# Row-maxima products as pairs of 64-row products, and the causal mask added by VectorE

## The diff under test

In the loop, the two maxima pieces of a slot are both put ahead of the slot's scores, and are issued as two products of 64 rows each: the first piece by rows 0 to 63 (`QS`, high half of the queries), the second by rows 64 to 127 (`QD`, a new tile with the same high half there). Only the high half of the queries enters the maxima there. Before the loop, the pieces remain products of 128 rows. The mask products of the maxima are gone everywhere; on diagonal pieces VectorE adds the mask `WM` and takes the maximum in one instruction. `QD` is filled by two more copies for each head. The semaphore counts follow.

```diff
-STACKED = 128
+STACKED = 160
+FIRST_STACKED = 128
+LATE_STACKED = 96
+LOW_STACKED = 64
...
-    for (e, p), place in zip(pieces(w), (first, second)):
-        place.append(("max", p, e))
+    first += [("max", p, e) for e, p in pieces(w)]
...
+        QD = sb("QD", [P, 2, S], F16)
...
-        MK = sb("MK", [P, 2, P], BF16)
+        MK = sb("MK", [P, P], BF16)
+        WM = sb("WM", [P, CH])
...
                 for at, of in STACKS[slot]:
                     sp.dma_start(QS[at:at + HD // 2, slot, :], SG[of:of + HD // 2, 0, :]).then_inc(stacked[slot], 16)
                     sp.dma_start(QS[HD + at:HD + at + HD // 2, slot, :], SG[of:of + HD // 2, 1, :]).then_inc(stacked[slot], 16)
+                    sp.dma_start(QD[HD + at:HD + at + HD // 2, slot, :], SG[of:of + HD // 2, 0, :]).then_inc(stacked[slot], 16)
...
                 bank = WK[:, bank_of(n), 0:w]
-                diagonal = k + w == (t + 1) * P
-                mm = pe.matmul(bank, QS[:, slot, t * P:(t + 1) * P], KK[:, slot, k:k + w],
-                               start=True, stop=not diagonal)
-                if diagonal:
-                    mm = pe.matmul(WK[:, bank_of(n), w - P:w], IDB[:, :], MK[:, 0, :], start=False, stop=True)
-                mm.then_inc(max_ready, 1)
+                pe.matmul(bank, QS[:, slot, t * P:(t + 1) * P], KK[:, slot, k:k + w],
+                          start=True, stop=True).then_inc(max_ready, 1)
+
+            def max_pair(p, n, slot):
+
+                for half, queries in enumerate((QS[0:HD, slot, :], QD[HD:P, slot, :])):
+                    t, k, w = PIECES[p + half]
+                    pe.matmul(WK[:, bank_of(n + half), 0:w], queries[:, t * P:(t + 1) * P],
+                              KK[half * HD:half * HD + HD, slot, k:k + w], start=True, stop=True).then_inc(max_ready, 1)
...
-                        max_piece(a, n, e % 2)
+                        if a % 2:
+                            max_pair(a - 1, n - 1, e % 2)
...
                 v.wait_ge(max_ready, h * MAXES + p + 1)
-                v.tensor_reduce(MP[:, t, k // CH:k // CH + 1], WK[:, bank_of(n), 0:w], AX.X, ALU.max)\
-                    .then_inc(piece_done, 1)
+                best = MP[:, t, k // CH:k // CH + 1]
+                if k + w == (t + 1) * P:
+                    v.tensor_tensor_reduce(out=WK[:, bank_of(n), 0:w], in0=WK[:, bank_of(n), 0:w], in1=WM[:, CH - w:CH],
+                                           scale=1.0, scalar=NEG, op0=ALU.add, op1=ALU.max, accum_out=best)\
+                        .then_inc(piece_done, 1)
+                else:
+                    v.tensor_reduce(best, WK[:, bank_of(n), 0:w], AX.X, ALU.max).then_inc(piece_done, 1)
```

More of the change, by code:

```diff
@@ L269, in build @@
         w_scaled, w_high, w_low = sem("w_scaled"), sem("w_high"), sem("w_low")
-        const_ready, kl_ready = sem("const_ready"), sem("kl_ready")
+        const_ready, kl_ready, mask_ready = sem("const_ready"), sem("kl_ready"), sem("mask_ready")
         rd2_ready, z_scaled = sem("rd2_ready"), sem("z_scaled")
@@ L395, in _ @@
             first_keys(1, second_half)
+            for at, of in STACKS[0]:
+                sp.dma_start(QD[HD + at:HD + at + HD // 2, 0, :], SG[of:of + HD // 2, 0, :]).then_inc(second_half, 16)
             sp.wait_ge(low_ready, 2 * NCH)
@@ L587, in scores @@
                 if diagonal:
-                    mm = pe.matmul(ST[:, n, n0:n0 + P], IDB[:, :], MK[:, 1, :], start=False, stop=True)
+                    mm = pe.matmul(ST[:, n, n0:n0 + P], IDB[:, :], MK[:, :], start=False, stop=True)
                 mm.then_inc(scores_ready, 1)
@@ L731, in pair @@
                             if c == 0:
-                                pe.wait_ge(stacked_low[g // UNITS % 2], i * (STACKED // 2) + (STACKED // 2) * (g // SLOTS + 1))
+                                pe.wait_ge(stacked_low[g // UNITS % 2], LOW_STACKED * (i + g // SLOTS + 1))
                             pe.wait_ge(mrow_stacked[c % 2], i * 64 + 32 * (g // UNITS) + 16 * (c // 2) + 16)
@@ L773, in _ @@
                     if a == 0:
-                        pe.wait_ge(first_stack, 128)
+                        pe.wait_ge(first_stack, FIRST_STACKED)
                     if PIECES[a][0] == 8 and PIECES[a][1] == 0:
-                        pe.wait_ge(second_half, 64)
+                        pe.wait_ge(second_half, LATE_STACKED)
                     max_piece(a, n + FIRST, 0)
@@ L787, in _ @@
                         pe.sem_inc(unit_summed, PBUF)
-                        pe.wait_ge(stacked_low[0], STACKED // 2)
+                        pe.wait_ge(stacked_low[0], LOW_STACKED)
                         pe.wait_ge(kl_ready, 1)
@@ L856, in _ @@
                 v.memset(w[:, WCOLS:WCOLS + WB], 0.0)
+            v.memset(WM[:, 0:CH - P], 0.0)
             link(v.memset(AM[:, :], 0.0))
@@ L884, in _ @@
             v.tensor_copy(IDB[:, :], mat(IDENT))
-            v.tensor_copy(MK[:, 0, :], mat(MASK_QK))
-            v.tensor_copy(MK[:, 1, :], mat(MASK_KQ)).then_inc(const_ready, 1)
+            v.tensor_copy(WM[:, CH - P:CH], mat(MASK_QK)).then_inc(mask_ready, 1)
+            v.tensor_copy(MK[:, :], mat(MASK_KQ)).then_inc(const_ready, 1)
             def split(c):
@@ L1134, in _ @@
                 elif kind == "max":
+                    if a == 0:
+                        v.wait_ge(mask_ready, 1)
                     max_of(a, n, 0)
@@ L1293, in pair @@
                         if k == 0:
-                            act.wait_ge(second_half, 64)
-                            act.wait_ge(first_stack, 128)
+                            act.wait_ge(second_half, LATE_STACKED)
+                            act.wait_ge(first_stack, FIRST_STACKED)
                             for slot in range(2):
@@ L1298, in pair @@
                                     act.wait_ge(stacked[slot], STACKED * (i + pairs - 1 + slot))
-                                act.wait_ge(stacked_low[slot], i * (STACKED // 2) + STACKED // 2 * pairs)
+                                act.wait_ge(stacked_low[slot], LOW_STACKED * (i + pairs))
                         high(k, i * ROPES + (pairs * ROPES + k))
```

## The program it belongs to

```python
q = jnp.einsum('bsd,qd->bsq', x, wq).reshape(B, S, H, D).transpose(0, 2, 1, 3)
kv_latent = jnp.einsum('bsd,ld->bsl', x, w_kv_down)
k = jnp.einsum('bsl,ql->bsq', kv_latent, w_k_up).reshape(B, S, H, D).transpose(0, 2, 1, 3)
v = jnp.einsum('bsl,ql->bsq', kv_latent, w_v_up).reshape(B, S, H, D).transpose(0, 2, 1, 3)
...
q = q * cos + _rotate_half(q) * sin
k = k * cos + _rotate_half(k) * sin
scores = jnp.einsum('bhsd,bhtd->bhst', q, k) / jnp.sqrt(jnp.float32(D))
causal = jnp.triu(jnp.full((S, S), -jnp.inf, dtype=jnp.float32), k=1)
probs = jax.nn.softmax((scores + causal[None, None]).astype(jnp.float32), axis=-1)
out = jnp.einsum('bhst,bhtd->bhsd', probs, v)
```

## Baseline

| | |
|---|---|
| median of 3 runs | 868.29 us (866.84 to 868.63) |
| the profiled execution's own time | 866.12 us |
| its span | 864.3 us |
| mean granted TensorE clock | 0.964 |
| TensorE busy | 789.9 us, 91% |
| weight loads (overlapping) | 525.3 us, 61% |
| VectorE busy | 661.4 us, 77% |
| ScalarE busy | 486.9 us, 56% |
| GpSimd busy | 664.5 us, 77% |

### Its profile

The page is one execution under the profiler, slowest core; times in us unless marked ns, Lnnn a source line. Parts: engine busy times, 40 slices in busy tenths (PEclk is TensorE's granted clock), DMA queues, the critical chain, the costliest instruction groups (busy, mean ns, idle before and its releaser), DMA issues.

```text
span 864.3 us, 24750 instructions
## 1 busy us (share of the span) xinstructions
PE 789.9 (91%) x10220; PEld 525.3 (61%) x10220; DVE 661.4 (77%) x1352; ACT 486.9 (56%) x849; POOL 664.5 (77%) x716
## 2 busy tenths in 40 slices
PE   2746899999999999999999999999999999999768
PEld 1324466766676667666676667666766666677325
DVE  6874688778877887788868886888788877775575
ACT  7630366656665656556655665565656655666543
POOL 1853599979998899889987998799979997888100
PEclk9866799999999999999999999999999999999989
DMA  9340003030213012301211030303030303000223
GB/s 264 90 103 1 1 2 75 2 75 2 52 26 75 2 27 51 70 7 27 51 38 38 2 75 6 72 2 75 2 76 2 75 2 74 2 3 2 51 49 98
DMA packets 19713, 37.71 MB, mean 44 GB/s; under 512 B 5521, under 2 KB 10769, under 8 KB 19601
## 3 DMA queue, kind: packets, MB, share of 16 engines
q1 hardware_dynamic: 19600, 36.13, 17.6%
HBM read 6.69 MB, written 1.05 MB: 9 GB/s over the span
## 4 chain that ended last, share of the span: by engine, by line
PE 75%; DVE 17%; ACT 3%; issue 2%; POOL 1%; DMA 0%; DVEq 0%; ACTq 0%
PE WK L557 12%; PE ST L585 11%; PE ST L584 11%; DVE MP L1005 7%; PE OO L604 7%; PE OO L606 6%; PE OO L602 6%; DVE WK L1047 2%; DVE XN L1050 2%; PE WK L544 2%; PE WK L614 2%; PE WK L546 2%; PE WK L545 2%; PE WK L569 1%; PE ST L588 1%
## 5 line engine op out<-in xcount | busy, mean ns | idle before, releaser
L1427 POOL TENSOR_TENSOR PL<-PR 128x512 f16<-128x512 f32 (+3 forms) x640 | 564.7, 913 | 106.3 <-ACT PR L1270 104.5
L1270 ACT ACTIVATE PR<-ST,SC 128x512 f32<-128x512 f32 (+3 forms) x640 | 376.5, 621 | 243.0 <-PE ST L585 137.9
L1005 DVE TENSOR_REDUCE MP<-WK 128x1 f32<-128x512 f32 (+3 forms) x640 | 372.8, 606 | 107.2 <-PE WK L557 87.5
L602 PE MATMUL OO<-LS,PR 128*128 128x65 f16 x2176 | 230.9, 192 | 0.9 <-POOL PL L1427 0.7
L604 PE MATMUL OO<-LS,PR 128*128 128x64 f16 x2176 | 230.4, 193 | 0.0
L606 PE MATMUL OO<-LS,PL 128*128 128x65 f16 x2176 | 229.9, 192 | 0.0
L557 PE MATMUL WK<-KK,QS 128*128 128x512 f16 (+3 forms) x640 | 225.4, 354 | 4.8 <-DVE XN L1050 2.3
L585 PE MATMUL ST<-QM,KL 65*128 65x512 f16 (+3 forms) x640 | 224.0, 350 | 0.0
L584 PE MATMUL ST<-QS,KK 128*128 128x512 f16 (+3 forms) x640 | 222.8, 348 | 0.0
L602 PEld LDWEIGHTS OO<-LS,PR 128*128 128x128 bf16 x2176 | 201.8, 97 | 28.6 <-POOL PL L1427 1.4
L604 PEld LDWEIGHTS OO<-LS,PR 128*128 128x128 bf16 x2176 | 200.2, 97 | 23.2 <-issue 0.2
(11 more groups left out here) (233 smaller groups left out, 820.7 us busy)
## 6 DMA issues: line engine op xcount, KB each, us to landing
QS<-SG SPq DMA_DIRECT2D x64, 128.0 KB, 2.3
KK<-SG SPq DMA_DIRECT2D x60, 128.0 KB, 2.3
QM<-SG SPq DMA_DIRECT2D x32, 128.0 KB, 2.4
KL<-SG SPq DMA_DIRECT2D x32, 128.0 KB, 2.4
SG<-COS SPq DMA_DIRECT2D x16, 128.0 KB, 2.3
X<-x SPq DMA_DIRECT2D x4, 256.0 KB, 4.0
COS<-cosT SPq DMA_DIRECT2D x2, 512.0 KB, 10.5
SIN<-sinT SPq DMA_DIRECT2D x2, 512.0 KB, 13.6
```

The source lines that it names most:

```text
L602: pe.matmul(o, PH[:, b, j, ts], LS[:, k0 + j, 0:L + 1], start=(k0 + j + t == 0), stop=False, skip_group_check=True)
L1005: v.tensor_reduce(MP[:, t, k // CH:k // CH + 1], WK[:, bank_of(n), 0:w], AX.X, ALU.max)\
L1270: act.activation(PR[:, g % PBUF, j, n0:CH], ST[:, scores_bank(g - LAG, j), n0:CH], ACT.Exp, scale=SC[:, 0:1]).then_inc(probs_ready, 1)
L1427: pool.tensor_tensor(PL[:, b, j, n0:CH], PR[:, b, j, n0:CH], PH[:, b, j, n0:CH], ALU.subtract)\
```

## On the chip

The kernel now needs 3.2% more time.

The changed kernel takes 894.43 us (median of 4 runs, 894.10 to 899.18) where the kernel before takes 867.57 us (4 runs, 865.78 to 868.63): a ratio of 1.0324 between the means, 95% interval 1.0285 to 1.0364. Between the medians it is slower by 26.9 us.

What follows compares the result with a forecast made beforehand. TensorE was taken to bound the loop: 8.1 us a pair of heads saved, 2.5 us of waits added, so 86 becomes about 80.7 us; 5.3 us over some 7.7 rounds gives 41 us less, 828 us, range 812 to 854.

Steps and rivals of the forecast that it cites:

- The forecast for a round: One loop round over a pair of heads: 86 us becomes about 80.7, 5.3 us less over some 7.7 rounds.
- 64-row products on different rows overlap: Maxima products of a slot run side by side, expected from four final-stage 32-row products ending in 1.13 us against 1.02 us.
- the overlap takes 3.2 us a head off TensorE: Maxima pieces in the loop: only the wider of two counts, leaving out 7,424 of 17,408 columns a head, 3.2 us.
- the mask products take 14 us off TensorE: Maxima in the loop: 16 mask products a head, about 0.055 us of issue time each, leave TensorE, 0.9 us a head.
- a masked piece 0.05 to 0.1 us more: VectorE's reduction with the mask add: extra time on each of 32 masked pieces, 2 to 3 us a pair of heads.
- bursts cost 2.5 us a round: Rotary and short diagonal slots: close engine floors open waits on VectorE and GpSimd, 2.5 us a pair of heads.
- products that don't overlap and a second pass on VectorE: Loop rival: no overlap, and 0.69 us more on 256 pieces; VectorE needs 92 us a pair, about 915 us; slower 0.07.
- The floors of VectorE and GpSimd: Forecast work in one loop round after the change: VectorE 72.5 us, GpSimd 75.6 us, close to TensorE's 78 us.
- The round taken as 86 us: Length assumed for one loop round over a pair of heads before the change, with TensorE busy 84.15 us of it.

## Review

### Why the prediction was wrong

The prediction was 828 us, faster by 41 us, with a range of 812 to 854; the kernel takes 894.43 us. The main cause of the loss is that both maxima pieces of a slot are now issued together, and neither before the banks of both are free: done by itself, with 128-row products and the mask on VectorE, this took the kernel from 860.71 to 883.87 us, 23.2 us. The second cause is that the change from 128 to 64 rows costs TensorE more than the overlap gives: with 64-row pairs in place of those products the kernel went from 883.87 to 894.43 us, 10.6 us. The mask's move was a gain of 6.1 us (866.82 to 860.71 us).

Whole kernels differ by a few us also outside the loop, where TensorE's granted clock goes between its two levels. In the loop the clock is full, and the rounds (from a transpose of row maxima to the same one of the next pair of heads) repeat within 0.2 us but for the last of the seven, which is shorter in every kernel, so they are the cleaner measure of the steps:

| kernel | median | one round | seven rounds | rest of the span | mean clock, 48 to 102 us |
|---|---|---|---|---|---|
| before | 867.57 | 90.24 | 626.5 | 237.8 | 0.62 |
| mask on VectorE alone | 860.71 | 89.62 | 622.1 | 236.5 | 0.68 |
| and both pieces together, 128 rows | 883.87 | 92.90 | 642.6 | 241.9 | 0.53 |
| and 64-row pairs: the change | 894.43 | 94.73 | 655.6 | 236.7 | 0.72 |

In a round the mask gives 0.6 us back, the joint issue costs 3.3 us and the 64-row pairs 1.8 us. The forecast for a round was 5.3 us less, and it became 4.5 us more. Of these 9.8 us, some 8 lie in the overlap, forecast at 6.4 us saved and measured at 1.8 us lost.

- **That 64-row products on different rows overlap: right.** Both of a pair start at 406.47 us in the trace after; with both on the same rows the kernel took 931.63 us, and TensorE was busy 51.6 us longer. The Trainium skill says the same in "TensorE: Matmul & The Clock Gate", section "The mechanism": such products run side by side, with starts some 4 ns apart; the trace agrees within its 0.01 us.
- **That the overlap takes 3.2 us a head off TensorE: this is the step that failed.** The columns were counted rightly, 47.6 us in the loop. What was left out is the way into 64 rows and back: 0.09 us on entering (0.12 for 0.03 us after a values product) and 0.10 us on leaving (0.32 for 0.22 us after 512 columns), where the trace shows the next weights loaded only after the pair has streamed. 307 times 0.19 us are 58 us. With every maxima product on 64 rows by itself, 614 such stretches, the kernel took 963.72 us, 103 us more than with 128 rows. The rows that the prediction used for the overlap, four 32-row products in a row in the last stage, hold no change of row count between neighbours, so they could show the overlap and not this.
- **That the mask products take 14 us off TensorE: right as work, too large as time.** The mask alone gave 6.1 us, 4.4 of them in seven rounds. For VectorE the prediction gave a masked piece 0.05 to 0.1 us more, from 693 ns against a mean of 606 ns; that mean mixes widths, and on 512 columns the plain maximum takes 686 ns and the one with the add 700 ns. As busy time the forecast was too large: 0.035 us a masked piece. What it lacked is latency: a read of the accumulator of 141 ns follows before the maximum is there, and the waits of the transposes for the reduced maxima went from 6.8 to 12.6 us. With the mask back on TensorE and the 64-row pairs kept, they were 7.7 us, not 13.6 us.
- **That bursts cost 2.5 us a round: near in size, and partly luck.** The prediction named the rotary slots and waits on VectorE, and there the waits are. But it took them as the price of a TensorE that runs ahead, and TensorE's work hardly fell. They came from the order: the kernel asks for two of three banks at once, and the four transposes made in the slots of a pair's first head are followed by 1.11, 0.94, 0.61 and 1.33 us until the pair, where 0.11 us stood before each. That is 3.5 us a round, 3.2 us without the four entries to 64 rows; with 128-row products issued together, the round grew by 3.3 us.
- **That the strongest way to a loss was products that don't overlap and a second pass on VectorE: wrong.** The kernel got slower with neither. The floors of VectorE and GpSimd were never reached; both are less busy per 86 us than before.
- **The round taken as 86 us** is 90.24 us by the transposes; 86 us was only the length of the stretch looked at. This moves the sum by little. The sum itself is slightly off: 86 less 8.1 and plus 2.5 is 80.4 us, not 80.7, which would have made 43 us and not 41.

The Trainium skill warns in "TensorEngine Tiling (Array Packing)", section "PSUM Bottleneck", that packing speeds up TensorE and not the emptying of PSUM. VectorE's emptying of a bank is indeed what the pairs wait for, 18.0 us in the kernel after. But this is not the price of packing here: the same two pieces as 128-row products, issued together, wait 17.6 us.

### What to carry to other kernels

Two half-height products side by side save the narrower one's columns, and the visit to 64 rows costs: here 0.19 us, as much as some 450 columns, so that by these figures a lone pair of 512 columns gains 0.02 us and a pair with a narrower piece loses. Count the visits, not only the columns, and look in the trace whether the weights of the next product load during the one before. Several pairs in one visit, which would share its cost, were not tried. Issuing two pieces as one unit also joins their waits: with three banks in turn, two at once take away the slack that let TensorE do other work while VectorE emptied the last one. And one of the parts, the mask on VectorE, was worth 0.6% alone; a change of several parts is worth timing apart. Where steps of a few us are compared, compare rounds of the loop too: here the time outside the loop moved by 5 us, together with the clock.

### What the runs showed of the hardware

- A change between products of 128 (or 65) rows and of 64 rows costs TensorE 0.09 us one way and 0.10 us the other, at the full clock; 65 rows next to 128 cost nothing (0.22 us apart at 512 columns, as between two of 128).
- Two 64-row products of 512 columns on different rows and banks take the time of one: the next product starts 0.32 us after their common start, and 0.53 us when both are on the same rows.
- VectorE's add-and-maximum with an accumulator output is two instructions, 700 ns on 128x512 and a read of 141 ns. Where VectorE's next instruction is ready, the two start at the same time (208.37 and 209.02 us in the trace of the kernel after).
